# Pad stores on ScalarE's queue, x loaded by batch, early constants, one more order check, and y weighted by VectorE

### What does this kernel compute?

```
def ffn(x):                                  # x: 2048 x 128
    scores = x @ gate_w.T                    # 8 experts
    mult1, mult2, idx = sparse_mixer_top2(scores, 0.01)
    for e in range(8):
        w_tok = mult1 * (idx[:, 0] == e) + mult2 * (idx[:, 1] == e)
        out += w_tok[:, None] * ((silu(x @ w1[e].T) * (x @ w3[e].T)) @ w2[e].T)   # 128 -> 512 -> 128
    return out

def attn(x):                                 # 4 heads of 32, linear attention within a batch
    q, k = relu(q), relu(k); v = concat(v, 1)
    out = (v k^T) q; out = out[:-1] / (out[-1:] + 1e-15)
    return out @ W_proj.T + b_proj

x = x + 0.5 * ffn(layernorm(x))
x = x + attn(layernorm(x))
x = x + 0.5 * ffn(layernorm(x))
```

### What does the change do?

- The eight pad stores of each layer leave SyncE's queue for ScalarE's, one each half step; the two stores of spare rows stay on SyncE, but come at half step 8, behind the first tiles' loads, instead of ahead of them. The constants that they need are written before GpSimd's first scatter instead of after its first twenty.
- x is loaded in eight parts of one batch instead of four of two batches, and its statistics are taken in eight parts, all ahead of the first routing.
- The second layer has a further check after batch 6, its routing takes batches 6 and 7 apart instead of the last groups of two and one, and the last three batches start at half steps 80, 88 and 97 instead of 78, 86 and 94.
- `weigh`, y times the row's weight out of PSUM, is done by VectorE instead of ScalarE.
- A tile's two table entries are read one behind the other, ahead of the waits.

```diff
@@ -23,12 +23,12 @@
 F = 512
 FC = F // P
 K = 2
-NL = 4
+NL = NB
 TL = NT // NL
 BL = NB // NL
 
 
-GROUPS = ((1, 2, 2, 3), (2, 1, 2, 2, 1))
+GROUPS = ((1, 2, 2, 3), (2, 1, 2, 1, 1, 1))
 TG = 3 * TPB
 
 
@@ -58,7 +58,7 @@
 
 
 
-CHECKS = tuple(tuple((m, full_after(m)) for m in ms) for ms in ((3, 4, 5), (3, 5, 7)))
+CHECKS = tuple(tuple((m, full_after(m)) for m in ms) for ms in ((3, 4, 5), (3, 5, 6, 7)))
 EARLY = tuple(c[-1][1] for c in CHECKS)
 M0 = 3
 
@@ -82,7 +82,7 @@
 
 
 STEP0 = (4, 45)
-START = (56, 59, 62, 66, 72, 78, 86, 94)
+START = (56, 59, 62, 66, 72, 80, 88, 97)
 WOVEN = GROUPS[0][-1]
 END = 2 * (STEP0[1] + NS + 2)
 AHEAD = 4
@@ -381,16 +381,12 @@
             sp.dma_start(wqkv_sb[:], w_qkv).then_inc(wattn_loaded, 16)
             sp.dma_start(wproj_sb[:], w_proj).then_inc(wattn_loaded, 16)
             sp.dma_start(bproj_sb[:], b_proj.broadcast_to([P, C])).then_inc(wattn_loaded, 16)
-            sp.wait_ge(consts_ready, 3)
-            for f in range(2):
-                sp.dma_start(sorted_rows[f][E * REG:XROWS, :].rearrange("(n p) r -> p n r", p=P),
-                             pad_rows[:, E:E + SPARE, :]).then_inc(pads_written, 16)
-
-            def write_pads(f):
-                sp.wait_ge(pad_tab_ready, f + 1)
-                for e in range(E):
-                    first = nc.sync.value_load(pad_tab[0:1, f, e:e + 1], min_val=0, max_val=E * REG - P)
-                    sp.dma_start(sorted_rows[f][bass.ds(first, P), :], pad_rows[:, e, :]).then_inc(pads_written, 16)
+
+            def spare_pads():
+                sp.wait_ge(consts_ready, 3)
+                for f in range(2):
+                    sp.dma_start(sorted_rows[f][E * REG:XROWS, :].rearrange("(n p) r -> p n r", p=P),
+                                 pad_rows[:, E:E + SPARE, :]).then_inc(pads_written, 16)
 
             def load_tile(f, c):
                 s = c % RING
@@ -399,6 +395,7 @@
                     sp.wait_ge(tables_ready[f], first_of.index(c) + 1)
                 w = c % WR
                 e = nc.sync.value_load(tile_tab[0:1, f, 0, c:c + 1], min_val=0, max_val=E - 1)
+                at = nc.sync.value_load(tile_tab[0:1, f, 1, c:c + 1], min_val=0, max_val=XROWS - P)
                 if c >= WR:
                     sp.wait_ge(up_ps_ready[f], c - WR + 1)
                 if f == 0 and c == 0:
@@ -417,7 +414,6 @@
                     sp.wait_ge(pads_written, 16 * (2 + E * (f + 1)))
                 if c >= RING:
                     sp.wait_ge(y_scattered[f][s], 16 * (c // RING))
-                at = nc.sync.value_load(tile_tab[0:1, f, 1, c:c + 1], min_val=0, max_val=XROWS - P)
                 sp.dma_start(xg[f][:, s, :], sorted_rows[f][bass.ds(at, P), :]).then_inc(xg_loaded[f][s], 16)
 
             def all_scattered(f):
@@ -452,8 +448,7 @@
                         if c == OUT_STEP[b] + 3:
                             store_out(b)
 
-            weave(step, ((lambda: write_pads(0), 15),),
-                  (lambda b: load_results(0, b), -4), (lambda b: write_pads(1) if b == NB - 1 else None, 19))
+            weave(step, ((spare_pads, 8),), (lambda b: load_results(0, b), -4))
             for b in range(len(OUT_STEP), NB):
                 load_results(1, b)
             for b in range(len(OUT_STEP), NB):
@@ -522,7 +517,7 @@
                 pool.wait_ge(var_ready, n + 1)
                 rstd_of(slice(TL * n, TL * (n + 1)), var_eps, rstd, rstd_ready)
 
-            for n in range(NL - 1):
+            for n in range(3):
                 load_rstd(n)
             g.memset(ones_col[:], 1.0)
             g.memset(pos[:], UNSET)
@@ -533,7 +528,8 @@
                        allow_small_or_imprecise_dtypes=True)
             g.iota(spare_row[:], [[P, NS]], base=E * REG - (NS - SPARE) * P, channel_multiplier=0,
                    allow_small_or_imprecise_dtypes=True).then_inc(consts_ready, 1)
-            load_rstd(NL - 1)
+            for n in range(3, NL):
+                load_rstd(n)
             g.memset(head_mask[:], 1.0)
             g.memset(vv[:, :, :, C:VW], 1.0).then_inc(pool_own, 1)
             pool.wait_ge(pool_own, own.next())
@@ -549,12 +545,12 @@
             g.affine_select(out=heads, in_=heads, compare_op=ALU.is_ge, fill=0.0, base=D - 1,
                             pattern=[[D, HEADS]], channel_multiplier=-1).then_inc(pool_own, 1)
             own.next()
+            pool.wait_ge(pads_cleared, 1)
+            g.iota(pad_rows[:, :, C:C + 1].bitcast(I32), [[P, E + SPARE], [0, 1]], base=K * T,
+                   channel_multiplier=1).then_inc(consts_ready, 1)
             for b in range(NB - WOVEN):
                 for j in range(TPB):
                     scatter(0, b, j)
-            pool.wait_ge(pads_cleared, 1)
-            g.iota(pad_rows[:, :, C:C + 1].bitcast(I32), [[P, E + SPARE], [0, 1]], base=K * T,
-                   channel_multiplier=1).then_inc(consts_ready, 1)
 
             def step(f, c, half):
                 if half == 1 and 0 <= c - 1 < ALWAYS:
@@ -646,20 +642,12 @@
                 act.wait_ge(gate_ps_ready[f], c + 1)
                 copy(silu[:, c % PR, :], gate_ps[:], ACT.Silu).then_inc(silu_ready[f], 1)
 
-            def weigh(f, c):
-                s = c % RING
-                act.wait_ge(y_ps_ready[f], c + 1)
-                nc.scalar.activation(y[f][:, s, :], y_ps, ACT.Copy, scale=xg[f][:, s, C + 1:C + 2]).then_inc(y_ready[f], 1)
-
             def tile(f, c):
                 x_copy(f, c)
                 silus(f, c)
-                weigh(f, c)
 
             def step(f, c, half):
                 if half == 0:
-                    if 0 <= c - 1 < ALWAYS:
-                        weigh(f, c - 1)
                     if 0 <= c + 1 < ALWAYS:
                         silus(f, c + 1)
                 else:
@@ -699,7 +687,19 @@
                     act.wait_ge(proj_ps_ready, b - 1)
                 copy(attT[:, b % 2, :], rows_ps).then_inc(attT_ready, 1)
 
-            weave(step, ((lambda: routing_tanh(NB - 1, 0), 6),),
+            def write_pad(f, e):
+
+                if e == 0:
+                    act.wait_ge(pad_tab_ready, f + 1)
+                    act.wait_ge(pads_cleared, 1)
+                    act.wait_ge(consts_ready, 3)
+                first = nc.scalar.value_load(pad_tab[0:1, f, e:e + 1], min_val=0, max_val=E * REG - P)
+                nc.scalar.dma_start(sorted_rows[f][bass.ds(first, P), :], pad_rows[:, e, :]).then_inc(pads_written, 16)
+
+            rest = [(lambda: routing_tanh(NB - 1, 0), 6)]
+            for e in range(E):
+                rest += [(lambda e=e: write_pad(0, e), 14 + e), (lambda e=e: write_pad(1, e), START[NB - 1] + 17 + e)]
+            weave(step, rest,
                   (routing_tanh, 14), (scores_copy, 12), (xnT_copy, 11), (xn, 10), (attT_copy, 7), (kv_copy, 4),
                   (q_copy, 4), (xn2T_copy, 3), (xn2_rows, 2))
 
@@ -924,6 +924,15 @@
                 dve.wait_ge(up_ps_ready[f], c + 1)
                 v.tensor_tensor(hT[:, c % PR, :], up_ps[:], silu[:, c % PR, :], ALU.mult).then_inc(hT_ready[f], 1)
 
+            def weigh(f, c):
+                s = c % RING
+                dve.wait_ge(y_ps_ready[f], c + 1)
+                v.tensor_scalar(y[f][:, s, :], y_ps, xg[f][:, s, C + 1:C + 2], None, ALU.mult).then_inc(y_ready[f], 1)
+
+            def tile(f, c):
+                products(f, c)
+                weigh(f, c)
+
             def y_sum(b, f=0):
                 dve.wait_ge(y_loaded[b], 16 * (f + 1))
                 v.tensor_tensor(Y[:, span(b), 0, :], Y[:, span(b), 0, :], Y[:, span(b), 1, :], ALU.add)\
@@ -983,11 +992,14 @@
                 x_and_experts(b, 1)
 
             def step(f, c, half):
-                if half == 1:
+                if half == 0:
+                    if 0 <= c - 1 < ALWAYS:
+                        weigh(f, c - 1)
+                else:
                     if 0 <= c + 1 < ALWAYS:
                         products(f, c + 1)
                     if c == ALWAYS:
-                        alone(dve, f, lambda i: products(f, i))
+                        alone(dve, f, lambda i: tile(f, i))
                     if f == 1:
                         for b in range(len(OUT_STEP)):
                             if c == OUT_STEP[b] + 2:
@@ -1033,20 +1045,17 @@
                 dve.wait_ge(rstd_ready, n + 1)
                 shift_of(slice(TL * n, TL * (n + 1)), mv, rstd, shift, shift_ready)
 
-            load_stats(0)
-            load_stats(1)
-            load_shift(0)
-            load_stats(2)
-            load_shift(1)
+            for n in range(NL):
+                load_stats(n)
+                if n:
+                    load_shift(n - 1)
+            load_shift(NL - 1)
             route_top(0, 0)
             route_choose(0, 0)
-            load_stats(3)
-            load_shift(2)
             route_count(0, 0)
             place_rows(0, 0)
             place_sums(0, 0)
             slot_rows(0, 0)
-            load_shift(3)
             for b in (2, 4):
                 route_top(b, 0)
```

### What does the profiler show before the change?

How to read it: one execution, slowest core, us unless ns; L and a number is a source line. 1 busy time by engine, 2 the same in 40 slices (tenths; PEclk the granted TensorE clock), 3 DMA queues, 4 the chain that set the end, 5 groups by cost and what they waited for, 6 DMA issues and landing times.

```text
span 364.3 us, 7787 instructions
## 1 busy us (share of the span) xinstructions
PE 277.9 (76%) x2241; PEld 264.1 (72%) x2241; DVE 146.8 (40%) x647; ACT 137.8 (38%) x369; POOL 159.1 (44%) x196
## 2 busy tenths in 40 slices
PE   0851059949999999979782668979997399999950
PEld 0640049949999999879672457969997399999940
DVE  7786005311222254645862290437562022222252
ACT  3830023414444445655440323444533044444420
POOL 4577405763333344432377437242776033333330
PEclk9999999999999999999997657989999699999995
DMA  6961376556676678443013444423644476676763
GB/s 219 406 270 60 110 232 246 184 195 230 222 264 235 225 268 279 146 164 110 9 45 109 162 151 142 160 98 134 224 133 155 162 255 235 231 250 237 242 194 101
DMA packets 42873, 68.27 MB, mean 187 GB/s; under 512 B 5553, under 2 KB 28465, under 8 KB 42705
## 3 DMA queue, kind: packets, MB, share of 16 engines
q1 hardware_dynamic: 38416, 58.65, 46.4%
q0 software_dynamic: 4416, 9.12, 7.6%
HBM read 16.79 MB, written 12.15 MB: 79 GB/s over the span
## 4 chain that ended last, share of the span: by engine, by line
PE 48%; SPq 13%; issue 12%; POOL 11%; DVE 7%; DMA 5%; ACT 4%; ACTq 0%; POOLq 0%; DVEq 0%
PE bank L1226 26%; PE bank L1236 12%; POOL sorted_rows L493 8%; SPq L401 3%; SPq L392 2%; SPq L406 2%; PE bank L1277 2%; SPq L393 2%; ACT xrow L596 2%; SPq L420 2%; DMA Y<-results 2%; PE bank L1208 2%; SPq L421 2%; POOL results L500 1%; POOL rstd L486 1%
## 5 line engine op out<-in xcount | busy, mean ns | idle before, releaser
L1226 PE MATMUL bank<-xT,w 128*128 128x128 f32 x1184 | 154.4, 286 | 0.9 <-ACT xT L583 0.6
L1226 PEld LDWEIGHTS bank<-xT,w 128*128 128x128 f32 x1184 | 147.3, 202 | 2.0 <-ACT xT L583 1.3
L500 POOL DMA_INDIRECT results<-y,xg x74 | 72.2, 975 | 113.2 <-ACT y L652 107.6
L925 DVE TENSOR_TENSOR hT<-bank,silu 128x512 f32<-128x512 f32 x74 | 50.9, 688 | 137.0 <-PE bank L1226 137.0
L1236 PE MATMUL bank<-w_sb,hT 128*128 x592 | 80.4, 280 | 0.7 <-ACT y L652 0.7
L493 POOL DMA_INDIRECT sorted_rows<-xrow,slot x64 | 61.9, 967 | 34.2 <-issue 17.6
L1236 PEld LDWEIGHTS bank<-w_sb,hT 128*128 128x128 f32 x592 | 73.9, 196 | 1.4 <-issue 0.8
L583 ACT ACTIVATE silu<-bank 128x512 f32<-128x512 f32 x74 | 44.2, 597 | 45.2 <-PE bank L1226 44.6
L1208 PE MATMUL bank<-ident,xg 128*128 128x128 f32 x74 | 21.6, 292 | 32.0 <-DMA xg<-sorted_rows 32.0
L583 ACT ACTIVATE xT<-bank 128x128 f32<-128x128 f32 x74 | 20.4, 276 | 67.1 <-PE bank L1208 67.1
L652 ACT ACTIVATE y<-bank,xg 128x128 f32<-128x128 f32 x74 | 27.1, 367 | 38.7 <-PE bank L1236 38.7
(11 more groups left out here) (134 smaller groups left out, 228.6 us busy)
## 6 DMA issues: line engine op xcount, KB each, us to landing
w<-w_all SPq DMA_DIRECT2D x74, 512.0 KB, 3.2
xg<-sorted_rows SPq DMA_DIRECT2D x74, 65.0 KB, 2.2
w_all<-w_in SPq DMA_DIRECT2D x2, 2048.0 KB, 12.5
Y<-results SPq DMA_DIRECT2D x16, 256.0 KB, 2.9
w_sb<-w_in SPq DMA_DIRECT2D x1, 2048.0 KB, 19.5
results<-y,xg POOLq DMA_INDIRECT x74, 2.4
sorted_rows<-pad_rows SPq DMA_DIRECT2D x16, 65.0 KB
X<-x_in SPq DMA_DIRECT2D x4, 256.0 KB, 4.1
```

The costliest lines, as they stand in the source:

```text
L500: g.indirect_dma_start(out=results[f], out_offset=bass.IndirectOffsetOnAxis(ap=xg[f][:, s, C:C + 1].bitcast(I32), axis=0), in_=y[f][:, s, ...
L925: v.tensor_tensor(hT[:, c % PR, :], up_ps[:], silu[:, c % PR, :], ALU.mult).then_inc(hT_ready[f], 1)
L1226: last = mm(ps[:, cols], w13[f][:, c % WR, i, cols], xT[:, c % PR, :], start=True, stop=True)
```

### How fast was the old version?

| | before |
|---|---|
| time, median of 3 runs | 368.85 us (365.76 to 371.23) |
| time of the profiled execution | 366.04 us |
| its span in the profile | 364.3 us |
| TensorE busy | 277.9 us (76%) |
| VectorE, ScalarE, GpSimd busy | 146.8, 137.8, 159.1 us |
| chain that ended last | PE 48%, SPq 13%, issue 12%, POOL 11%, DVE 7%, DMA 5%, ACT 4% |

### Did it help?

The edit saved 5.2% of the run time.

| | before | after |
|---|---|---|
| time, median | 370.02 us (365.76 to 371.23) | 350.67 us (348.67 to 354.8) |
| time of the profiled execution | 366.04 us | 351.07 us |
| its span | 364.3 us | 349.3 us |
| TensorE busy | 277.9 us | 281.7 us |
| VectorE, ScalarE, GpSimd busy | 146.8, 137.8, 159.1 us | 173.7, 112.5, 160.3 us |

The ratio is 0.9479, with a 95% interval of 0.937 to 0.9588: the kernel is faster by 5.2%. From the page of the kernel after: its span, the chain that ended last, and the weighting of y, which answers to the first of the earlier trace rows.

The account below looks back on a forecast made before the run. TensorE was taken to set the pace where tiles follow each other, with the change acting at three places where it stands idle. 368.85 - 7 (start) - 4 - 6 (pads) + 1 (weighting) was given as 352 us, range 340 to 361.

Parts of the forecast that it names:

- the three gaps: TensorE's idle time at 30.5 to 49.7, 66 to 82 and 270 to 290 us: 19.2, 4.9 and 7.9 us, 32 in all.
- The start: First tile: early constants and spare-row stores behind tile loads start it some 10 us earlier, less 3 for statistics; net 7.
- Eight rounds of statistics: VectorE ahead of the first routing: eight rounds instead of three double-size ones make the first scatter, before at 16.8 us, 3 us later.
- The pads: Eight pad stores per expert layer, some 10 us of SyncE's queue; on ScalarE they cost TensorE little, gaining 4 and 6 us.
- two fixed windows: 66 to 82 and 270 to 290 us: TensorE idle 4.9 and 7.9 us, of which 4 and 6 were taken as gain.
- The added check and the later starts: The added check and later last batches: taken as nothing, plus or minus 3 us.
- The weighting: Weighting y on VectorE instead of ScalarE: VectorE has room, but tiles wait in the attention stretch; minus nothing, plus 1 us.
- The rival of the forecast: Start gives nothing; half of 74 tiles wait 0.7 us for VectorE's weighting, plus 26, less 10: 385 us; slower given 0.03.

### Why was the prediction right, and which terms were off?

The forecast was 352 us, with a range of 340 to 361; 350.67 us were measured. The direction, the place and the mechanism were right; but that the sum came so close is luck, because two terms that were too small stood against a loss that was not in it. (Its terms, 368.85 - 7 - 4 - 6 + 1, make 352.85, not 352.)

**The main cause.** TensorE stood still three times because SyncE's queue issued pad stores instead of loading tiles, or waited to issue them. With only the sixteen pad stores put back on SyncE the kernel took 367.89 us instead of 350.67; with only the old start put back (constants behind twenty scatters, the spare rows ahead of the first tile) it took 363.74 us. Either undoing takes away most of the gain of 19.4 us; both together weren't tried. In the traces the three gaps gave 14.6, 6.6 and 10.1 us, 31.3 together.

**The start was put at 7 us, and the first tile came 14.6 us earlier.** Two parts of that term failed. Eight rounds of statistics ahead of the routing were taken to delay the first scatter by 3 us; it started at 16.1 us, 0.7 earlier than before. And the earlier start was counted from the moment the stores left, at 42.2 us, while another 4.4 us of table read, weight copy and second read stood between them and the first row load at 46.6; after the change those run while the rows are still being scattered, so that the row load leaves at 33.0 us. That is 13.6 of the 14.6 us; the last one lies between the row load and the first product. What the trace had to be asked was the time of the first row load, not of the stores ahead of it. Of the 14.6 us, 4.1 came back at tile 5, where the two stores of spare rows, 910 KB, now stand in the stream of tile loads: its step took 6.53 us, and 2.83 and 2.46 us in the two runs with them ahead of the first tile again. 2.5 us of the step are TensorE's wait for the row load. Behind that wait the granted clock was 0.50, that is 1.2 of 2.4 GHz, from 58 to 60 us, and the tile's sixteen matmuls with the first weights took 3.35 us instead of 1.79.

**The pads were put at 10 us (4 + 6), and gave 16.7.** The error was to take TensorE's idle time in two fixed windows, 4.9 and 7.9 us, less something for ScalarE, as the limit. The steps from tile to tile say more: before, tile 8 of the first layer came 9.60 us after tile 7, and tiles 15 and 16 of the second came after 4.54 and 11.37 us, where 2.79 is the pace. Against the steps of the kernel after, that is 6.6 and 10.1 us. The windows hid the rest: they end before the late tile's product, and some of what they count as busy ran at the lower of the two clocks. The mean granted clock was 0.95 and 0.88 there, and 0.50 (1.2 of 2.4 GHz) from 288 to 290 us, right behind the second layer's stop. ScalarE took the stores without a loss that the steps show: tiles 6 to 8, during which it issued them, followed each other in 2.8 to 3.0 us.

**9.2 us were lost where the forecast had nothing: the order of two reads.** Reading a tile's expert and its row position together, ahead of the waits, looked like the removal of a wait and was not priced. It put the tile's two transfers back to back; the read behind them then took 0.85 instead of 0.60 us and the second issue 0.44 instead of 0.34. SyncE's loop went from 2.64 us to 3.0 us a tile, past TensorE's 2.79, and became the pace wherever the tiles loaded ahead were used up, at the end of both layers' full stretches: SyncE's share of the chain that ended last rose from 13 to 28%. With only the two reads apart again, the kernel took 341.48 us, 9.2 us less, the intervals of the two ratios don't meet, and in the full stretches tiles followed each other in 2.79 us.

On such a read the Trainium skill, "DMA: Bandwidth & Descriptors", section "Latency and other measured facts", gives a floor of about 600 ns for a `tensor_load`. The traces agree only in part: the read behind a row load has a median of 0.60 us in the kernel before, but the one behind a weight copy 0.27 us, and the one behind two transfers 0.85 us. Why a read takes longer behind transfers no run here shows.

**The added check and the later starts were taken as nothing, plus or minus 3.** Undone, they cost 4.8 us (355.49), outside that bound, though the two intervals touch. By the products, 2.2 us were lost at tiles 12 to 21, which the check releases earlier, and 3.3 us behind them, as a loop without a lead would lose them; that this is the reason was argued and not tried.

**The weighting was put at plus 1, and is not seen:** back on ScalarE the kernel took 351.55 us, within the interval of the change. The rival of the forecast, in which VectorE's late weighting ate the gain, does not occur: by the page of the kernel after, TensorE's products with the second weights waited 3.2 us in all for the weighted y (0.7 before), not 26.

The parts don't add up: undone one by one, they are worth 17.2, 13.1, 4.8, 0.9 and minus 9.2 us, 26.8 in all, against 19.4 for the change. Each but the last was tried with the slow loop in place, which can't win back a lead that is lost; that may be why. How much each would be worth with the fast loop wasn't tried.

### What carries over to other kernels?

Look for what a full queue is kept from issuing: a few small stores with register addresses can hold back the loads that the busiest engine waits for, and another engine's queue may take them at little cost, as ScalarE's did here. Before a loop of transfers is rearranged, compare its round with the pace of the engine that it feeds; here a loop of 2.64 us under a pace of 2.79 cost nothing, and at 3.0 it set the pace once its lead was gone. And price a start by the first instruction that does useful work, and a stop by the steps of the work itself, not by idle time in a window.

### What did the runs show of the hardware?

The time of a register read on SyncE depended on the transfers issued just before it (medians): 0.27 us behind a weight copy, 0.60 behind a row load that had a read ahead of it, 0.85 behind a weight copy and a row load back to back; and the second of two transfers back to back took 0.44 us to issue instead of 0.34.

Eight pad stores held SyncE's queue for about 9.5 us in the first layer and 9.0 in the second. In the kernel before, the timeline of SyncE shows the first eight in the place of tile loads (from one weight copy to the next 12.14 us instead of 2.64):

```profile
64.64 0.50 SPq L406 DMA_DIRECT2D w<-w_all  x1
65.91 1.10 SPq L421 DMA_DIRECT2D xg<-sorted_rows  x1
67.92 8.15 SPq L393 DMA_DIRECT2D sorted_rows<-pad_rows  x8
76.78 0.51 SPq L406 DMA_DIRECT2D w<-w_all  x1
```

The Trainium skill, "DMA: Bandwidth & Descriptors", section "Issuing engines are not separate DMA queues", says that issuing from several engines saves only the sequencer's time to issue, usually small beside the transfer. The runs agree with the first half: taking the stores off SyncE's queue was worth 17.2 us, no more than the 18.5 us that their issue had held it. They don't agree with the second half here: issuing one store of 65 KB, with its register read, took about 1.2 us, beside 2.2 us from issue to landing for a row load of the same size.

Two stores of 455 KB delayed other transfers in both places that were tried. In the stream of tile loads they made the step to tile 5 longer by 4.1 us; among the weight loads at 14.2 us they let the first scattered rows be read 3.2 us later, though the scatters were issued at the same time.
